# Bias-row transfers on another queue, two GpSimd fills in another place

### Which function is being tuned?

```python
def _mha(q_in, k_in, v_in, wq, bq, wk, bk, wv, bv, wo, bo, mask):
    q = (q_in @ wq + bq)...                    # the same for k and v; 16 heads of 16
    scores = jnp.where(mask == 0, -1e9, q k^T / 4)
    return (softmax(scores) @ v) @ wo + bo
n = _layernorm(x)
a = _ln(n + _mha(n, n, n, s_..., tgt_mask), ln1_g, ln1_b)
a = _ln(a + _mha(a, ctx, ctx, c_..., src_mask), ln2_g, ln2_b)
f = relu(a @ ff_w1 + ff_b1) @ ff_w2 + ff_b2
x = x + tanh(g_xattn) * _ln(a + f, ln3_g, ln3_b)
x = x + tanh(g_ffn) * ffn(_layernorm(x))       # gate, up, down; ternary weights, 8-bit inputs
```

### Which lines change?

ScalarE's list now begins with `set.rows`, the issue of the two bias-row transfers, which SyncE's list had as its second step. On GpSimd the fills of `ident_huge` and `xrow` leave the step `const` and become a step `huge` of their own with the semaphore `u_huge`, behind the first root (`0:Ap.norm`) and ahead of `spread`.

```diff
-        0:set.w.0 0:set.zero.0 0:Ap.T 0:Ap.Q 0:set.w.1 ...
+        0:set.rows 0:set.w.0 0:set.zero.0 0:Ap.T 0:Ap.Q 0:set.w.1 ...
     "POOL": """
-        0:set.const 0:Ap.norm 0:set.spread 1:Ap.norm 0:set.heads ...
+        0:set.const 0:Ap.norm 0:set.huge 0:set.spread 1:Ap.norm 0:set.heads ...
     "SP": """
-        0:set.load.x 0:set.rows 0:set.load.2 0:set.load.4 0:set.load.6 ...
+        0:set.load.x 0:set.load.2 0:set.load.4 0:set.load.6 ...
...
-        N_CONST = N_FIRST + 6
+        N_CONST = N_FIRST + 4
...
         # block.sync, and the same lines added to block.scalar as elif what == "rows"
-                if what == "rows":
-                    eng.wait_ge(u_const, N_FIRST + 1)
-                    for q, part in enumerate((bhi, blo)):
-                        eng.wait_ge(u_split, q + 1)
-                        eng.dma_start(brows[q:q + 1, :], part).then_inc(u_brow, 16)
...
         # block.tensor, scores_max of the first block; the same in VectorE's "mask"
-                        eng.wait_ge(u_const, N_CONST)
+                        eng.wait_ge(u_huge, 2)
...
         # block.gpsimd
-                    const(eng.tensor_scalar(ident_huge[:, :], ident[:, :], HUGE, None, ALU.mult))
-                    const(eng.memset(xrow[:, :, :], 0.0))
                     assert n_const[0] == N_CONST
+                elif what == "huge":
+                    eng.tensor_scalar(ident_huge[:, :], ident[:, :], HUGE, None, ALU.mult).then_inc(u_huge, 1)
+                    eng.memset(xrow[:, :, :], 0.0).then_inc(u_huge, 1)
```

More of the change, by code:

```diff
@@ L87 @@
 PREPARE = (
-    [("set", n) for n in ("const", "spread", "heads", "rows", "mask", "gate", "scales")]
+    [("set", n) for n in ("const", "huge", "spread", "heads", "rows", "mask", "gate", "scales")]
     + [("set", "zero", n) for n in range(2 * NG)] + [("set", "w", n) for n in (*HEADS_APART, 8, 9)] + [("set", "load", n) for n in ("x", "cx", "ln", 2, 4, 6, *range(8, 13))] + [("set", "bv", i) for i in range(2)]
@@ L132 @@
     "ACT": """
[L133 to L142, removed]
@@ L143 @@
-        1:C.F.1.1 0:E.DN.0.1 1:E.TQ.0 0:E.Q2.1 1:E.GU.0.0 0:E.DN.1.0 0:E.DN.1.1 1:E.GU.0.2 1:E.TQ.1
-        1:E.GU.1.0 1:E.GU.1.2 1:E.Q2.0 1:E.DN.0.0 1:E.DN.0.1 1:E.Q2.1 1:E.DN.1.0 1:E.DN.1.1
+        0:set.rows 0:set.w.0 0:set.zero.0 0:Ap.T 0:Ap.Q 0:set.w.1 0:Ap.K 0:Ap.V 0:set.w.5 1:Ap.T
+        0:set.zero.1 1:Ap.Q 0:set.zero.2 0:Bp.V 1:Ap.K 0:set.bv.0 0:set.zero.3 0:A.M.0 0:set.bv.1
+        0:A.scores.0.0 0:set.w.8 0:A.M.1 0:set.gate 0:A.scores.0.1 0:set.w.4 1:Ap.V 0:A.scores.1.0
+        0:A.scores.1.1 0:A.O.0 0:Bp.K 1:A.M.0 0:set.abs.0 0:A.O.1 0:set.w.9 1:A.scores.0.0 1:Bp.V 0:Bp.T
@@ new lines @@
+        0:set.abs.1 1:A.scores.0.1 0:Bp.Q 1:A.M.1 0:set.scale.0 1:A.scores.1.0 0:set.scale.1
+        1:A.scores.1.1 1:A.O.0 1:Bp.K 0:set.clip.0 0:set.clip.1 1:A.O.1 0:B.M.0 0:set.abs.2
+        0:B.scores.0.0 1:Bp.T 0:B.scores.0.1 1:Bp.Q 0:B.M.1 0:set.scale.2 0:B.scores.1.0 0:B.O.0
+        0:set.clip.2 0:B.scores.1.1 1:B.M.0 0:B.O.1 0:C.T.0 1:B.scores.0.0 0:C.F.0.0 1:B.scores.0.1
+        0:C.F.0.1 0:C.T.1 1:B.M.1 0:C.F.1.0 1:B.O.0 0:C.F.1.1 0:E.TQ.0 1:B.scores.1.0 0:E.GU.0.0 1:C.T.0
+        1:B.scores.1.1 0:E.GU.0.2 1:C.F.0.0 1:C.F.0.1 1:B.O.1 0:E.TQ.1 0:E.GU.1.0 0:E.Q2.0 0:E.GU.1.2
@@ L145 @@
+        1:C.T.1 0:E.DN.0.0 1:C.F.1.0 1:C.F.1.1 0:E.DN.0.1 1:E.TQ.0 0:E.Q2.1 1:E.GU.0.0 0:E.DN.1.0
+        0:E.DN.1.1 1:E.GU.0.2 1:E.TQ.1 1:E.GU.1.0 1:E.GU.1.2 1:E.Q2.0 1:E.DN.0.0 1:E.DN.0.1 1:E.Q2.1
+        1:E.DN.1.0 1:E.DN.1.1
     """,
@@ L167 @@
     "POOL": """
[L168 to L174, removed]
+        0:set.const 0:Ap.norm 0:set.huge 0:set.spread 1:Ap.norm 0:set.heads 0:A.scores.0.0
+        0:A.scores.0.1 0:A.scores.1.0 0:A.scores.1.1 0:A.W.0 0:A.W.1 1:A.scores.0.0 1:A.scores.0.1
+        1:A.scores.1.0 1:A.scores.1.1 1:A.W.0 1:A.W.1 0:B.scores.0.0 0:B.scores.0.1 0:C.base
+        0:B.scores.1.0 0:B.scores.1.1 0:B.W.0 0:B.W.1 1:B.scores.0.0 1:B.scores.0.1 0:C.stats.0
+        0:E.norm.0 1:B.W.0 0:E.quant.0 1:B.scores.1.0 0:C.stats.1 1:B.scores.1.1 0:E.norm.1 1:C.base
+        1:C.stats.0 0:E.quant.1 0:E.Q2.0 1:B.W.1 1:E.norm.0 0:E.Q2.1 1:E.quant.0 1:C.stats.1 1:E.norm.1
+        1:E.quant.1 1:E.Q2.0 1:E.Q2.1
     """,
     "SP": """
-        0:set.load.x 0:set.rows 0:set.load.2 0:set.load.4 0:set.load.6 0:Ap.inQ 0:Ap.inK 0:set.load.8
-        1:Ap.inQ 1:Ap.inK 0:set.load.ln 0:set.bv.0 0:set.bv.1 0:set.load.10 0:set.load.9 0:set.load.cx
+        0:set.load.x 0:set.load.2 0:set.load.4 0:set.load.6 0:Ap.inQ 0:Ap.inK 0:set.load.8 1:Ap.inQ
+        1:Ap.inK 0:set.load.ln 0:set.bv.0 0:set.bv.1 0:set.load.10 0:set.load.9 0:set.load.cx
         0:set.load.11 0:Bp.inK 0:Bp.inQ 0:set.load.12 1:Bp.inK 1:Bp.inQ 0:E.DN.0.2 0:E.DN.1.2 1:E.DN.0.2
@@ L519, in build @@
         u_dve, u_gain, u_act, u_late = sem("u_dve"), sem("u_gain"), sem("u_act"), sem("u_late")
-        u_spread = sem("u_spread")
+        u_spread, u_huge = sem("u_spread"), sem("u_huge")
         u_split, u_brow, u_bvb, u_bvs, u_bvrow = sem("u_split"), sem("u_brow"), sem("u_bvb"), sem("u_bvs"), sem("u_bvrow")
@@ L637, in prepare @@
             def prepare(what, n=0):
-                if what == "rows":
-                    eng.wait_ge(u_const, N_FIRST + 1)
-                    for q, part in enumerate((bhi, blo)):
-                        eng.wait_ge(u_split, q + 1)
-                        eng.dma_start(brows[q:q + 1, :], part).then_inc(u_brow, 16)
-                elif what == "bv":
+                if what == "bv":
                     at = BCOL["s_bo" if n == 0 else "c_bo"]
@@ L991, in prepare @@
                                    heads_apart(raw[n][:, 0:D])[:, 0, :, :, :], ACT.Copy).then_inc(u_apart[n], 1)
+                elif what == "rows":
+                    eng.wait_ge(u_const, N_FIRST + 1)
+                    for q, part in enumerate((bhi, blo)):
+                        eng.wait_ge(u_split, q + 1)
+                        eng.dma_start(brows[q:q + 1, :], part).then_inc(u_brow, 16)
                 elif what == "zero":
```

### Where does the old version spend its time?

One profiled execution on the slowest core, in us unless ns is written; L12 is line 12 of the kernel. 1 busy time (PEld: TensorE's weight loads), 2 busy tenths in 40 slices (PEclk: granted clock), 3 DMA queues, 4 the chain that ended last, 5 costly groups with the idle time before them and its releaser, 6 DMA issues.

```text
span 171.1 us, 3943 instructions; the slowest of 8 cores (166.2 to 171.1 us)
## 1 busy us (share of the span) xinstructions
PE 141.9 (83%) x1520; PEld 107.7 (63%) x1520; DVE 115.8 (68%) x305; ACT 98.9 (58%) x130; POOL 72.1 (42%) x126
## 2 busy tenths in 40 slices
PE   0155959799999999998998799998999769968682
PEld 0123847467777887775776489996879329733351
DVE  2520462878457795269924788689699889798971
ACT  1450286869657889999699617624561244432452
POOL 7509500006873397561478634912864311221000
PEclk9999999999999999999999999999999999999999
DMA  5755479998499702847007000000000000000001
GB/s 134 174 178 226 87 114 216 190 118 199 138 340 360 90 5 56 185 168 89 0 5 121 0 4 0 6 4 0 0 4 0 0 4 0 4 33 0 0 31 61
DMA packets 8022, 14.30 MB, mean 84 GB/s; under 512 B 1454, under 2 KB 6212, under 8 KB 7365
## 3 DMA queue, kind: packets, MB, share of 16 engines
q1 hardware_dynamic: 7394, 13.91, 35.0%
q10 hardware_dynamic: 611, 0.15, 0.5%
HBM read 9.32 MB, written 0.52 MB: 58 GB/s over the span
## 4 chain that ended last, share of the span: by engine, by line
PE 55%; issue 14%; DVE 13%; POOL 8%; ACT 8%; DVEq 0%; POOLq 0%; ACTq 0%
PE lin_B L711 9%; PE st L860 4%; PE st L862 4%; PE lin_B L719 4%; PE lin_A L711 4%; PE smax L830 4%; PE lin_C L711 3%; PE st L855 2%; PE smax L826 2%; ACT ehi L1056 2%; PE smax L823 2%; DVE late L1327 2%; PE lin_C L719 2%; POOL lrs L1444 2%; PE smax L688 1%
## 5 line engine op out<-in xcount | busy, mean ns | idle before, releaser
L1455 POOL TENSOR_TENSOR elo<-e,ehi 128x256 f16<-128x256 f32 x64 | 44.3, 723 | 33.5 <-ACT ehi L1056 33.4
L1444 POOL TENSOR_TENSOR lrs<-lve,neghalf 128x1 f32<-128x1 f32 (+1 forms) x18 | 10.8, 600 | 36.7 <-DVE lve L1182 36.7
L860 PE MATMUL st<-stk_Q,stk_K 128*128 128x128 f16 x128 | 16.9, 219 | 0.8 <-ACT ehi L1056 0.5
L1220 DVE TENSOR_REDUCE nm_A<-smax 128x4 f32<-128x512 f32 x16 | 10.7, 686 | 5.3 <-PE smax L830 5.1
L1220 DVE TENSOR_REDUCE nm_B<-smax 128x4 f32<-128x512 f32 x16 | 10.7, 685 | 4.5 <-PE smax L830 4.2
L860 PEld LDWEIGHTS st<-stk_Q,stk_K 128*128 128x128 f16 x128 | 12.5, 98 | 1.6 <-ACT ehi L1056 0.7
L830 PEld LDWEIGHTS smax<-stk_K,stk_Q 128*128 128x128 f16 x128 | 9.8, 98 | 5.4
L830 PE MATMUL smax<-stk_K,stk_Q 128*128 128x128 f16 x128 | 12.4, 219 | 0.0
L879 PE MATMUL av<-vhi_all,ehi 128*128 128x17 f16 x128 | 11.1, 171 | 0.0
L719 PE MATMUL lin_B<-w,late 128*128 128x256 f16 x96 | 11.1, 273 | 0.0
L882 PE MATMUL av<-vhi_all,elo 128*128 128x17 f16 x128 | 11.1, 170 | 0.0
(11 more groups left out here) (281 smaller groups left out, 423.6 us busy)
## 6 DMA issues: line engine op xcount, KB each, us to landing
late<-in_ff_w SPq DMA_DIRECT2D x2, 1024.0 KB, 8.7
late<-in_pairs SPq DMA_DIRECT2D x2, 512.0 KB, 7.5
stk_Q<-qk_AQ SPq DMA_DIRECT2D x8, 128.0 KB, 5.5
stk_K<-qk_AK SPq DMA_DIRECT2D x8, 128.0 KB, 5.4
late<-in_w_gate SPq DMA_DIRECT2D x1, 1024.0 KB, 8.0
late<-in_w_up SPq DMA_DIRECT2D x1, 1024.0 KB, 15.1
stk_K<-qk_BK SPq DMA_DIRECT2D x8, 128.0 KB, 5.1
stk_Q<-qk_BQ SPq DMA_DIRECT2D x8, 128.0 KB, 4.3
```

The source lines that it names most:

```text
L860: eng.matmul(dst, stk[st_.g, "K"][:, h, tok], stk[st_.g, "Q"][:, h, tok], start=(s == "B"), stop=False, skip_group_check=True)
L1220: eng.tensor_reduce(nm[s][:, b, 4 * part:4 * part + 4], smax[(turn - 1) % 2][:, :].rearrange("p (h k) -> p h k", h=4), AX_X, ALU.max, nega ...
L1444: eng.tensor_tensor(lrs[n][:, a:b], lve[n][:, a:b], neghalf[:, 0:b - a], ALU.pow).then_inc(ln_rstd[n], 1)
L1455: eng.tensor_tensor(elo[:, (k - 1) % NE, at], e32[:, (k - 1) % 2, at], ehi[:, (k - 1) % NE, at], ALU.subtract).then_inc(elo_ready, 1)
```

### What were the times without the change?

| | us |
|---|---|
| time, median of 3 runs | 171.44 (170.67 to 172.43) |
| the profiled execution | 172.88 |
| its span on the slowest core (core 1) | 171.1 |
| spans of cores 0 to 7 | 167.9, 171.1, 166.2, 169.3, 168.9, 167.8, 170.5, 170.2 |
| busy on core 1: TensorE, VectorE, ScalarE, GpSimd | 141.9, 115.8, 98.9, 72.1 |
| of the span on the chain that ended last | TensorE 55%, issue 14%, VectorE 13%, GpSimd 8%, ScalarE 8% |

### What was predicted before the run?

The prediction took the first query projection's bias matmul, waiting for the bias rows, as the bound. Only the rows' earlier landing counted: 0.4 us off 171.4 gave 171.0 us, range 169.4 to 172.8; fills and earlier weight loads counted nothing.

### Did it help?

The edit cost 2.4% of the run time.

| | before | after |
|---|---|---|
| time, median (all runs), us | 171.94 (170.67 to 172.64) | 175.51 (175.41 to 176.35) |
| ratio to before, 95% interval | | 1.0244 (1.0194 to 1.0294) |
| spans of the 8 cores in the profiled execution, us | 166.2 to 171.1, mean 169.0 | 171.6 to 173.5, mean 172.6 |
| bias rows' copy on GpSimd begins, cores 0 to 7, us | 9.85, 13.02, 9.47, 11.79, 10.87, 10.60, 11.54, 11.51 (mean 11.08) | 13.41, 14.47, 13.27, 14.87, 14.15, 15.12, 14.36, 13.86 (mean 14.19) |
| first bias matmul, mean of the cores, us | 13.10 | 16.13 |

The kernel is slower by 2.4% (1.9 to 2.9%), by the ratio of the fast runs. The two medians are 3.6 us apart, a ratio of 1.021, inside that interval.

What follows compares the result with a forecast made beforehand.

Steps and rivals of the forecast that it cites:

- The time hangs on the matmul that waits for the copied bias rows: End of first query projection: TensorE's bias matmul starts at 14.96 us after 2.04 us idle, behind GpSimd's copy from 13.02.
- The rows land with the gate row ahead of them in ScalarE's queue, at 12.64 us on core 1, 0.38 sooner than before: Bias rows on ScalarE's queue land with the gate row at 12.64 us against 13.02; 0.4 us taken off.
- The later weight loads are issued some microseconds earlier, and no weight is waited for: SyncE's later weight loads go out some microseconds sooner; no weight is waited for in this stretch, so nothing was counted.
- the ways to be wrong: Strongest way to slower: weight loads fill ScalarE's queue's draining time, rows land 2 us later, 173.4 us; over 1% slower: 0.20.
- At most 2.04 us can be won on the slowest core, and little can show, since the next core ended only 0.6 us sooner: TensorE's idle time before the bias matmul caps the gain at 2.04 us; second slowest core ended at 170.5 us.
- The moved fills delay nothing and win nothing: GpSimd's two fills: first root 0.61 us sooner, worth nothing; moved fills end long before 13.02 us, so delay nothing.

### Why was the prediction wrong?

The forecast was no measurable change, 171.0 us in a range of 169.4 to 172.8. The kernel took 175.5 us, 2.4% more. The main cause: with the bias rows' issue and its wait gone from SyncE's list, 1.5 MB of weight loads, which had stood behind it, were issued at 2.6 us instead of 6.0. The DMA engines, which were about as busy before (a share of 0.91 from 4 to 12 us, and 0.92 after), now served much of that ahead of the two bias rows (11 KB): 2.98 MB had been moved by the rows' last packet instead of 1.80 MB. GpSimd's copy of the rows, which TensorE's first bias matmul waits for, began at 14.2 us on average instead of 11.1. With the rows left on ScalarE's queue and only the loads held back to 6.5 us, it began at 10.6 and the kernel took 1.0009 of the time before (0.9967 to 1.0050).

- **The time hangs on the matmul that waits for the copied bias rows: held.** Rows on average at 8.7, 11.1, 12.3, 14.2 and 15.7 us gave ratios of 0.9926, 1, 1.0167, 1.0244 and 1.0289. Not so near 11 us: with only the fills moved, and with the loads held, the rows came 0.5 us sooner than before the change, and the ratios were 1.0064 and 1.0009. TensorE's wait for the rows rose from 2.04 us on the slowest core to 5.41, and from a mean of 0.63 us to 4.04.
- **The rows land with the gate row ahead of them in ScalarE's queue, at 12.64 us on core 1, 0.38 sooner than before: this is the step that failed.** The landing of the gate row was read from the kernel before, as if the queue's speed were its own. It depends on what the other queue carries: over the cores, the gate row took 7.7 us to land before the change and 10.1 after it. On core 1 it landed at 13.6 us, and the copy of the rows began at 14.47: 0.9 us of the error is the gate row's delay, and another 0.9 the rows' distance behind it. So the rows came 1.45 us later there instead of 0.38 sooner.
- **The later weight loads are issued some microseconds earlier, and no weight is waited for: a term put at nothing that cost it all.** TensorE did wait for none of these weights, and nothing was gained by having them sooner. (ScalarE waited for the first weight pair, which the change left in its place, until 6.3 to 7.4 us over the cores; before, until 5.9 to 8.8.) What the earlier loads cost the rows wasn't in the sum, though it stood among the ways to be wrong. That sentence named the mechanism and gave 2 us and 173.4 us for it, which was above the end of the stated range. The rows came 3.1 us later on average, so its size was also too small.
- **At most 2.04 us can be won on the slowest core, and little can show, since the next core ended only 0.6 us sooner: bounds for the gain only.** Core 1 had the latest rows of all cores (13.02 us), and the others had theirs at 9.5 to 11.8, with less or no wait. That left them more to lose: the rows came 1.45 us later on core 1 and 3.80 later on core 2. After the change every core had its rows at 13.3 us or later, and the eight spans, 166.2 to 171.1 us before, lay between 171.6 and 173.5.
- **The moved fills delay nothing and win nothing: nothing measured speaks against it in the changed kernel.** The first root began at 5.74 us instead of 6.26, and with only the rows moved the ratio was 1.0234, beside 1.0244 with the fills moved too, each within half a per cent. With only the fills moved it was 1.0064 (1.0023 to 1.0105), which stays unexplained.

The size adds up from rows of the trace. The first bias matmul came 3.03 us later on average (13.10 to 16.13 us). The eight value-projection matmuls behind it took 3.04 us on average instead of 2.35, 0.69 more. That makes 3.72 us. The key projection behind them began 3.83 us later (17.28 to 21.11), the first scores 3.86 us later (32.58 to 36.44), and the mean span grew by 3.56. So all of it was lost by about 21 us and little was made up later. That the value projection is slower because TensorE was idle longer before it is likely but not shown: it took 2.20 us where TensorE never waited for the rows and 3.14 us with a mean wait of 5.24, yet on single cores it scatters from 1.89 to 3.62 us.

Two things hold the rows up in the changed kernel, and they add. With masks, value biases and gates issued behind the rows, they came at 12.3 us instead of 14.2: the small inputs, by their place in the queue or by their own traffic, were worth 1.9 us. With the loads held as well they came at 8.7 us: the early weight loads were worth 3.6 us, as they were with the small inputs left ahead (14.2 to 10.6). Of the two only the early loads are new: before the change the same small inputs were under way too, and the rows came at 11.1 us. The Trainium skill says in "DMA: Bandwidth & Descriptors", section "Issuing engines are not separate DMA queues", that DMAs started by different engines run on the same 16 DMA engines and interleave. By that rule a change of queue doesn't take a small transfer out of the way of a large one, and the runs agree: on ScalarE's queue, with the loads on SyncE's, the rows came at 14.2 us with the early loads and at 10.6 with the held ones. Standing behind the same early loads in SyncE's own queue they came at 15.7, so a queue of their own won them at most 1.5 us.

### What carries over to other kernels?

A wait in an engine's list of DMA issues also holds back what stands behind it. Before such a wait is moved, look at what is then issued sooner, and at which small transfer with a waiting reader will meet it on the DMA engines. Here holding 1.5 MB back until 6.5 us and putting the small inputs that aren't needed yet behind the rows turned a ratio of 1.0244 into 0.9926. A landing time read from one kernel holds only for its traffic, and a bound from the idle time of the slowest core limits the gain, not the loss.

### What did the runs show of the hardware?

- Two transfers of 5.5 KB each, from on-chip memory to on-chip memory, needed from at most 3.5 us (issued at 4.2, copied at 7.7) to 12 us (issued at 4.4, copied at 16.5) from the first issue until the copy began, by what else was under way.
- The value biases, 2 KB, took 7.4 to 10.2 us to land beside the early loads and 6.7 to 8.6 us before the change, over the cores. On the slowest core after the change they took 10.2 us, and the 512 KB pair issued at the same moment took 8.3.
- Mean busy shares of the DMA engines of 0.91 and 0.92 went with rows at 11.1 and at 14.2 us. So the share alone didn't tell here how long the small transfers would take; the amount moved ahead of them, 1.80 and 2.98 MB, did.
- The first bias matmul took 0.39 us after TensorE's 5.41 us of idle time, and 0.42 us on a core where TensorE hadn't waited for the rows, both at a granted clock of 1.00. The same shape took 0.27 us once TensorE had worked for some time (it does so from 19.7 us in the kernel with the fills alone, on its slowest core).
